# The place of projections and output turns among TensorE's work in a step of window attention

## The diff under test

In `pair` of TensorE, the five pieces stand behind the step's scores and ahead of the turn of probabilities of two steps earlier; before, they stood behind that turn and behind the weighting. The weighting stays behind the turn. Other engines' programs are the same.

```diff
             def pair(p, par, first=False, left=AHEAD):
                 for n in range(SLOTS):
                     scores(p, n, par)
-                    if n >= T_LAG:
-                        turn(p, n - T_LAG)
-                    elif not first:
-                        turn(p - 1, n - T_LAG + SLOTS)
-                    if n % 4 == 3:
-                        if n > 3:
-                            weigh(p, (n - 7) // 4, par)
-                        elif not first:
-                            weigh(p - 1, 3, 1 - par)
                     if n == OUT_AT and not first:
                         turn_out(2 * p - 1, 1)
                     if n == NH + OUT_AT:
                         turn_out(2 * p, 0)
                     if n == Q_AT and left == AHEAD:
                         proj_q(p + 2, par)
                     if n == K_AT and left == AHEAD:
                         proj_k(p + 2, par)
                     if n == V_AT and left >= 1:
                         proj_v(p + 1, 1 - par)
+                    if n >= T_LAG:
+                        turn(p, n - T_LAG)
+                    elif not first:
+                        turn(p - 1, n - T_LAG + SLOTS)
+                    if n % 4 == 3:
+                        if n > 3:
+                            weigh(p, (n - 7) // 4, par)
+                        elif not first:
+                            weigh(p - 1, 3, 1 - par)
```

## The program it belongs to

```python
x = x + _L0_conv_ref(_gn(x), qkv_w, qkv_b, proj_w, proj_b, bias_table)     # window attention
x = x + _L1_conv_ref(_gn(x), ...)                                          # deformable convolution, 8 groups, 3 x 3 points
...
# in _L0_conv_ref; xw: (128 windows, 256 tokens, 128 channels)
qkv = xw @ qkv_w.T + qkv_b
attn = jnp.einsum('whnd,whmd->whnm', q, k) * scale
attn = jax.nn.softmax(attn + bias[None], axis=-1)
out = jnp.einsum('whnm,whmd->whnd', attn, v)
...
out = out @ proj_w.T + proj_b
```

## Baseline

| what | value |
|---|---|
| time, median of 3 runs | 3090.03 us (3088.76 to 3091.59) |
| the profiled execution: its own time, its span | 3090.55 us, 3088.9 us |
| TensorE matmuls busy (PE) | 2695.0 us, 87% |
| VectorE busy (DVE) | 2669.5 us, 86% |
| ScalarE busy (ACT) | 1809.3 us, 59% |
| GpSimd busy (POOL) | 1298.5 us, 42% |
| attention, 600 to 1000 us: PE / DVE / ACT busy | 365.0 / 333.5 / 354.9 us of 400 |

### Its profile

The page is one execution under the profiler, slowest core; times in us unless marked ns, Lnnn a source line. Parts: engine busy times, 40 slices in busy tenths (PEclk is TensorE's granted clock), DMA queues, the critical chain, the costliest instruction groups (busy, mean ns, idle before and its releaser), DMA issues.

```text
span 3088.9 us, 78195 instructions
## 1 busy us (share of the span) xinstructions
PE 2695.0 (87%) x22424; PEld 2179.7 (71%) x22424; DVE 2669.5 (86%) x6489; ACT 1809.3 (59%) x3504; POOL 1298.5 (42%) x1893
## 2 busy tenths in 40 slices
PE   1898988999999999999678999999877799999998
PEld 0565565666666666666567888898876799889988
DVE  3788888888888888888667999999987799999998
ACT  0788888888888888888434433343211444333421
POOL 3333343333333333333345555644650555655550
PEclk9999999999999999999899999999999899999999
DMA  7998998888888888888675455544434644444433
GB/s 186 168 158 162 167 157 143 139 147 138 148 138 147 138 147 138 148 138 146 157 210 179 133 152 149 154 148 145 118 124 139 207 144 130 138 135 136 129 117 108
DMA packets 430398, 456.02 MB, mean 148 GB/s; under 512 B 81021, under 2 KB 346621, under 8 KB 429156
## 3 DMA queue, kind: packets, MB, share of 16 engines
q1 hardware_dynamic: 414244, 442.72, 63.9%
q0 software_dynamic: 15936, 10.67, 2.2%
HBM read 296.90 MB, written 156.60 MB: 147 GB/s over the span
## 4 chain that ended last, share of the span: by engine, by line
DVE 26%; issue 11%; DMA 7%; PE 4%; DVEq 2%; ACT 0%; SPq 0%; ACTq 0%
DVE prod L1797 18%; DMA vring<-vals 3%; DVE tt L1781 2%; DVE my L1776 2%; DMA off_out<-off 1%; DMA vring<-attended 1%; DVE x L1808 1%; PE sum_ps L1599 1%; PE wt_ps L1528 1%; PE sum_ps L1550 1%; DVE x L1716 1%; PE sum_ps L1499 1%; DVE reach L1737 1%; PE om_ps L1513 1%; DVEq L1795 1%
## 5 line engine op out<-in xcount | busy, mean ns | idle before, releaser
L734 ACT ACTIVATE prob<-sbias,nmax 128x256 f32<-128x256 f32 x2048 | 922.4, 501 | 177.9 <-DVE nmax L827 166.5
L827 DVE CUSTOM_DVE_ANT_0 sbias<-s_ps,nbias 128x256 f32<-128x256 f32 x2048 | 769.3, 419 | 214.3 <-PE s_ps L619 205.1
L1797 DVE TENSOR_TENSOR prod<-vring,wt_ps 128x1920 f32<-128x1920 f32 (+3 forms) x512 | 900.4, 1810 | 4.9 <-DMA vring<-vals 2.2
L1550 PE MATMUL sum_ps<-ident,prod 128*128 128x128 f32 x6400 | 748.6, 274 | 26.2 <-DVE prod L1797 25.5
L1550 PEld LDWEIGHTS sum_ps<-ident,prod 128*128 128x128 f32 x6400 | 717.2, 141 | 65.4 <-DVE prod L1797 39.8
L632 PE MATMUL pt_ps<-ident,prob 128*128 128x128 f32 x4096 | 641.4, 279 | 131.0 <-ACT prob L734 130.5
L632 PEld LDWEIGHTS pt_ps<-ident,prob 128*128 128x128 f32 x4096 | 455.4, 141 | 258.1 <-DVE probT L836 145.4
L1653 ACT ACTIVATE hat<-off,one_col 128x576 f32<-128x576 f32 x128 | 140.1, 1095 | 594.5 <-DVE tt L1781 594.5
L552 POOL CAST parts<-qk 128x1024 bf16<-128x1024 f32 x64 | 66.4, 1037 | 851.4 <-ACT qk L727 851.4
L619 PE MATMUL s_ps<-stack 96*128 96x256 bf16 x2048 | 397.1, 275 | 7.9 <-DMA stack<-parts_dram 7.1
L836 DVE COPY probT<-pt_ps 128x512 f32<-128x512 f32 x512 | 351.5, 686 | 1.6 <-PE pt_ps L632 1.6
(11 more groups left out here) (200 smaller groups left out, 3224.1 us busy)
## 6 DMA issues: line engine op xcount, KB each, us to landing
stack<-parts_dram SPq DMA_DIRECT2D x768, 128.0 KB, 7.3
vring<-vals SPq DMA_DIRECT2D x270, 320.0 KB, 2.9
parts_dram<-parts SPq DMA_DIRECT2D x64, 768.0 KB, 3.3
off_out<-off SPq DMA_DIRECT2D x64, 432.0 KB
strips<-x SPq DMA_DIRECT2D x68, 256.0 KB, 3.5
far_sums<-nothing SPq DMA_DIRECT2D x64, 256.0 KB, 3.7
attended<-on SPq DMA_DIRECT2D x256, 64.0 KB
x<-x SPq DMA_DIRECT2D x64, 256.0 KB, 4.7
```

What stands on the lines that cost most here:

```text
L734: ins = nc.scalar.activation(prob[:, n % 4, half, :], sbias[:, n % SBIAS, half, :], ACT.Exp, bias=nmax[:, n % SBIAS, half:half + 1], scale ...
L827: ins = nc.vector.tensor_tensor_reduce(out=sbias[:, n % SBIAS, half, :], in0=s_ps[:, n % 2, half, :], in1=nbias[:, h, half, :], scale=1.0, ...
L1550: mm = nc.tensor.matmul(sum_ps[:, par, r * H:(r + 1) * H], prod[:, r % 2, dx, dy * C:(dy + 1) * C], ident[:], start=(r + dx + dy == 0), st ...
L1797: nc.vector.tensor_tensor(prod[:, r % 2, first:last].rearrange("p a (t c) -> p (a t) c", c=CG), vring[:, at:at + wide].rearrange("p a (t c ...
```

## Forecast, written ahead of the run

The change acts in attention alone, where TensorE, ScalarE and VectorE hand one tile round. About 0.35 us a pair times 64 is 22 us, taken as 20, giving 3110 us, range 3092 to 3132.

## Measured

Run time went up by 0.96%.

The kernel after takes 3120.55 us (median of 4 runs, 3112.56 to 3122.37) against 3089.4 us before in the same comparison: ratio 1.0096, 95% interval 1.0081 to 1.0111. It is slower by 31 us. The profiled execution has a span of 3119.4 us; the last output turn of attention begins at 1537.6 us, against 1507.4 us before. So 30.2 of the 30.5 us of span arise up to the end of attention, and the deformable stage behind it takes what it took. From the first output turn to the last, attention takes 1433.1 us, against 1403.8 us before.

A forecast was written before the change was run, and what follows sets the result against it.

The forecast's parts named there:

- main term: Output turns in attention: ScalarE copies the output behind the awaited exponential, so next scores come later; about 0.35 us a pair.
- term of 0 for the projections: Projections at steps 0, 4 and 8: no wait to fill, next scores after the same sum of work; 0 us each.
- Output turn at step 14: Step 14: output turn waits for ScalarE's copy, next scores 0.4 us later; 0.3 to 0.35 us stay after slack.
- Output turn at step 6: Step 6: scores of step 7 pushed by about 0.35 us, but next turn held by its exponential; 0 to 0.1 us.
- a return in ScalarE's phase: Attention as a whole: a later phase of ScalarE may return a little, so 20 us taken instead of 22.
- The opposite case: Projections start with less gap behind scores: 0.2 us gained at each of three, 3074 us; chance of faster 0.14.

## Looking back

### Why the prediction was right in direction and range, and short in size

The forecast was slower, 3110 us, with a range of 3092 to 3132; 3120.55 us was measured. It expected 20 us more, and 31 us came. The mechanism of its main term was right; its term of 0 for the projections was wrong.

**Main cause: the two output turns, and more weakly two of the three projections, now stand in front of a turn of probabilities, but wait for something that ScalarE makes only after the exponential of that very turn.** For the output turns the forecast took this as its main term: ScalarE copies the output right behind the exponential for which the turn of probabilities waits, so an output turn put ahead of that turn can't fill the wait; it lengthens it. This was right. After the change TensorE waits 74.6 us (200 to 1500 us) for the copy, a wait that had been absent there, and at one step 14 it stood idle for 1.05 us while the turn behind was ready for the last 0.60 us of it. With the output turns alone moved the kernel took 3111.98 us against 3088.64 us, 23 of the 31 us. With the whole change kept and ScalarE's copy put ahead of its exponential the kernel took 3088.88 us against 3088.64 us: steps 14 and 15, 0.30 us longer a pair with the whole change, were now 0.14 us shorter than before the change, and this balanced the 0.13 us of the projections, which stayed. The same exchange in ScalarE without the change in TensorE cost 5 us (3093.59 against 3088.64 us), so it is no gain by itself: what counts is whether the two orders fit each other.

**Output turn at step 14: expected 0.3 to 0.35 us a pair, measured 0.30.** Step 14 grew from 1.89 to 2.33 us, and step 15 gave 0.14 us of it back (1.95 to 1.81), from the slack that the turn there had ahead of its exponential.

**Output turn at step 6: expected 0 to 0.1 us, measured 0.01** in the whole change, and 0.07 with the outputs alone moved. Step 6 grew by 0.37 us and step 7 shrank by 0.36 us: the next turn, held by its exponential, had started 0.55 us behind its scores, and now started 0.22 us behind them.

**The projections: expected 0, and this step was wrong.** The forecast took it that the pieces do the same sum of work in another order. It did not look at when their inputs arrive. The cost was 0.13 us a pair, 8 us. The projection of k waits until ScalarE has read q, that of v until it has read k, and both reads stand right behind the exponential of the turn. They end some 0.14 us after the start of the scores, and no wait of the projection's matmul shows in the summary of waits. But the weight load is late: it starts 0.05 us after the end of the read, which is 0.19 us behind the scores and not 0.12 us. Steps 4 and 8 grew by 0.07 and 0.06 us. With the projections alone moved the kernel took 3096.37 against 3088.64 us (ratio 1.0031, 1.0017 to 1.0044); with ScalarE's two reads put ahead of their exponentials on top of that, 3088.48 against 3088.67 us. The projection of q, which needs nothing recent, cost at most 0.01 us in the same place.

**The sum.** 0.30 + 0.01 + 0.07 + 0.06 + 0.03 (step 3) - 0.01 (step 0) = 0.46 us a pair, times 64 is 29.4 us. The forecast had 0.35 us and took off 2 us for a return in ScalarE's phase. The output turns cost 0.31 us a pair, 20 us, which is the whole of what it forecast; most of the miss is the 0.13 us of the projections, 8 us. The 0.03 us at step 3 is one delay of 1.2 us in one pair, at the border of the two loops in which most pairs run, and not a cost of each. The two pairs there took 2.5 us more in all than before the change; why they did is open. The two parts measured alone make 1.0091 x 1.0031 = 1.0122, a little over the 1.0096 of both, and the intervals overlap. The step times show the same sign: steps 4 to 7 grew by 0.07 us with the output turns alone moved, by 0.06 us with the projections alone and by only 0.08 us with both, so the two delays there overlap for the most part.

**The opposite case did not come about.** The forecast's way to a faster kernel supposed that a projection starts with less gap behind scores than behind a turn. At the step of q it does: it starts 0.23 us behind the scores, and 0.44 us behind a turn. But the pieces only change places. The turn now comes 0.86 us after the projection, where the next scores came 0.87 us after it, and these scores come 0.44 us after the turn. The step of q stayed at 1.53 to 1.54 us.

**The order of the matmuls is kept whatever is ready.** The Trainium skill, "TensorE: Matmul & The Clock Gate", section "Step-by-step: what each phase is for", says that TensorE's reordering reaches only to pulling weight loads ahead of running matmuls, while the matmuls keep program order. The trace agrees: after the change the turn whose input was there at 722.98 ran at 724.07, behind the output turn that waited until 723.58. Where the input of a projection had arrived early, its weight load began 0.12 us after the start of the scores, beneath their 0.39 us; where ScalarE's read ended only after that start, it began at 0.19 us.

### What to carry to other kernels

An idle row, a line of the profile that gives an engine's idle time and what ended it, says what an engine waits for, and not that any other work can be put there: work fills a wait only if its own inputs are there before the thing waited for. Look up the producer's program order first; if both inputs come from one engine in sequence, the consumer should take them in that sequence, or the producer's two instructions must be exchanged along with it (here, against the kernel before: TensorE's order alone changed 1.0096, ScalarE's alone 1.0027, both 1.0003). The last figure still holds the 0.13 us of the projections. By the step times, moving the output turns alone, with ScalarE's copy first, should save 0.14 us a pair, an estimate of 9 us; that kernel was not run. A sum by equal amounts of work misses delays shorter than an instruction; compare the start of each weight load with the matmul ahead of it, and the step times before and after, averaged over all repeats.

### What the runs showed of the hardware that was not expected

An input that arrives while the matmul ahead still runs can cost time although the profile names no wait of the matmul for it: a weight load begun 0.07 us later made the projection of k 1.09 us long in place of 1.02 us, and together with that of v this was 0.13 us a pair, 8 us of the kernel. A copy of 0.56 us put ahead of an exponential delayed the turn of probabilities behind that exponential by only 0.32 us. The two overlap by some 0.1 us (the copy is 0.58 us long there, and the exponential starts 0.47 us after it), and the copy began 0.12 us before the exponential's own input was there.
